# A two-layer transformer kernel on eight cores: where weight casts, weight folding, small statistics and weight loads are placed

**Trace summary.** One profiled execution on the slowest core, in us unless ns is written; L12 is line 12 of the kernel. 1 busy time (PEld: TensorE's weight loads), 2 busy tenths in 40 slices (PEclk: granted clock), 3 DMA queues, 4 the chain that ended last, 5 costly groups with the idle time before them and its releaser, 6 DMA issues.

```text
span 4340.2 us, 45815 instructions; the slowest of 8 cores (4296.7 to 4340.2 us)
## 1 busy us (share of the span) xinstructions
PE 3411.5 (79%) x16411; PEld 1414.8 (33%) x16736; DVE 2637.4 (61%) x4777; ACT 2032.6 (47%) x2339; POOL 906.7 (21%) x868
## 2 busy tenths in 40 slices
PE   4888946787999945548998467899897379978997
PEld 1333322232333312223443123333332134433443
DVE  5666457666644458865555676655444466586457
ACT  1111113466777726662333135667784255436443
POOL 2222200000011003225565000000000123234333
PEclk8878767899999968778999689999998689989999
DMA  5111021113111044426566111111101500031004
GB/s 171 49 49 59 15 92 49 49 59 85 58 48 48 31 133 144 140 76 172 177 176 181 53 62 51 44 44 40 39 20 38 197 25 25 15 135 50 1 1 146
DMA packets 93476, 330.50 MB, mean 76 GB/s; under 512 B 12416, under 2 KB 16000, under 8 KB 88384
## 3 DMA queue, kind: packets, MB, share of 16 engines
q1 hardware_dynamic: 93248, 327.56, 22.9%
HBM read 228.94 MB, written 98.57 MB: 75 GB/s over the span
## 4 chain that ended last, share of the span: by engine, by line
PE 52%; DVE 35%; ACT 6%; DMA 3%; issue 3%; SPq 0%; POOL 0%; DVEq 0%; POOLq 0%; ACTq 0%; another core or an unknown queue 0%
PE pp L764 8%; PE pp L649 8%; PE pp L790 8%; DVE s_rcp L830 6%; PE pp L853 6%; PE pp L654 5%; PE pp L1316 4%; PE pp L807 3%; PE pp L1271 3%; ACT f_yg L1303 2%; PE pp L633 1%; DVE s_bst L859 1%; DVE s_y L860 1%; DVE s_x L866 1%; DVE f_r L1295 1%
## 5 line engine op out<-in xcount | busy, mean ns | idle before, releaser
L773 ACT ACTIVATE s_probs<-pp,s_negM 128x1024 bf16<-128x1024 f32 (+2 forms) x1152 | 1141.7, 1040 | 772.8 <-PE pp L764 765.2
L790 PE MATMUL pp<-s_probs,s_v 128*128 128x512 bf16 (+3 forms) x2271 | 667.5, 376 | 91.8 <-DVE s_feat L832 78.5
L764 PE MATMUL pp<-s_q,s_kT 128*128 128x512 bf16 (+3 forms) x2219 | 664.9, 380 | 31.2 <-DMA s_q<-qspill 17.0
L830 DVE RECIPROCAL s_rcp<-pp 128x512 f32<-128x512 f32 x128 | 429.7, 3357 | 126.3 <-PE pp L827 122.2
L780 POOL TENSOR_SCALAR_AFFINE_SELECT s_probs<-s_probs 128x256 bf16<-128x256 bf16 x256 | 107.9, 422 | 1682.8 <-ACT s_probs L773 1671.2
L853 PE MATMUL pp<-s_wq,s_feat 128*128 128x512 bf16 x1003 | 290.4, 439 | 153.2 <-DVE s_rcp L830 96.1
L1271 PE MATMUL pp<-f_h,f_w 128*128 128x512 bf16 x1501 | 364.3, 390 | 16.1 <-ACT f_h L1246 13.9
L807 PE MATMUL pp<-s_probs,ones 128*32 128x512 bf16 (+4 forms) x2302 | 247.1, 384 | 126.1 <-DVE s_lo L820 124.3
L790 PEld LDWEIGHTS pp<-s_probs,s_v 128*128 128x128 bf16 x2304 | 225.3, 101 | 355.9 <-DVE s_feat L832 91.6
L1281 POOL TENSOR_TENSOR f_sq<-f_yg 128x512 bf16<-128x512 bf16 x192 | 210.6, 1097 | 579.4 <-ACT f_yg L1276 573.3
L764 PEld LDWEIGHTS pp<-s_q,s_kT 128*128 128x128 bf16 x2304 | 195.7, 102 | 323.9 <-issue 128.3
(11 more groups left out here) (182 smaller groups left out, 5168.4 us busy)
## 6 DMA issues: line engine op xcount, KB each, us to landing
s_x<-x SPq DMA_DIRECT2D x64, 512.0 KB, 4.0
xbuf<-s_x SPq DMA_DIRECT2D x64, 512.0 KB, 2.6
s_fqi<-qwT SPq DMA_DIRECT2D x48, 512.0 KB, 5.1
s_fsc<-scT SPq DMA_DIRECT2D x48, 512.0 KB
qspill<-s_qst SPq DMA_DIRECT2D x16, 1024.0 KB, 7.1
s_q<-qspill SPq DMA_DIRECT2D x16, 1024.0 KB, 4.9
m_x<-xbuf SPq DMA_DIRECT2D x32, 512.0 KB, 5.0
xbuf<-m_x SPq DMA_DIRECT2D x32, 512.0 KB, 2.6
```

What stands on the lines that cost most here:

```text
L764: s_tok[i] = PE(lambda e, kc=kc, q0=q0, c0=c0, b=b, h=h, qt=qt: e.matmul(PS[b][:, c0:c0 + 512 - q0], S.kT[:, h, kc * 128:(kc + 1) * 128], ...
L773: tok = AC(lambda e, b=b, w=w, sl=sl, h=h, qt=qt: e.activation(S.probs[:, sl, 0:w], PS[b][:, 0:w], AF.Exp, bias=S.negM[:, h, qt:qt + 1], s ...
L790: tok = PE(lambda e, kc=kc, q0=q0, c0=c0, sl=sl, h=h, po=po, first=first, last=last: e.matmul(po[:, q0:512], S.v[:, kc, h * 128:(h + 1) * ...
L830: r = DV(lambda e: e.reciprocal(S.rcp[:, k, :], MISC), t)
```

**Old kernel.**

| what | value |
|---|---|
| three timed runs | 4516.64 us median, 4347.83 to 4528.47 |
| the profiled execution | 4341.71 us, span 4340.2 us (slowest of 8 cores, 4296.7 to 4340.2) |
| PE busy | 3411.5 us, 79% |
| DVE busy | 2637.4 us, 61% |
| ACT busy | 2032.6 us, 47% |
| POOL busy | 906.7 us, 21% |
| HBM traffic | 330.50 MB, 76 GB/s over the span |
| chain that ended last | PE 52%, DVE 35%, ACT 6%, DMA 3%, issue 3% |

**Computes.**

```python
x = L0_attn_x                                            # (8, 4096, 1024) f32, one item per core
# layer 0
x = x + _layernorm(_L0_attn_ref(_layernorm(x), gamma0, w_qkv0, w_out0))
x = x + _layernorm(_L0_ffn_ref(_layernorm(x), rhs))      # int8-quantised x @ rhs, rescaled
# layer 1
x = x + _layernorm(_L1_attn_ref(_layernorm(x), gamma1, w_qkv1, w_out1))
x = x + _layernorm(_L1_ffn_ref(_layernorm(x), ...))      # three residual blocks, below

def _attn_ref(x, gamma, w_qkv, w_out):                   # 8 heads of 128
    xn = x / max(norm(x), 1e-12) * 32 * gamma
    q, k, v = split(xn @ w_qkv.T)
    return causal_softmax(q * 128**-0.5 @ k.T) @ v @ w_out.T

def _L1_ffn_ref(h, ...):
    for blk in range(3):
        y = qlora(h, 2*blk)                              # h @ (q/7.5-1)*scale + bias + low rank
        y = gelu(layernorm(y) * ln_gamma + ln_beta)
        h = qlora(y, 2*blk + 1) + h
```

**Change tried.** In layer 0's first phase the casts of the Q and V weights are written one at a time behind the first 16 groups of chunk 0, where before they all stood ahead of the first group; the weight loads are issued in another order. The statistics of the token tiles take their square roots on ScalarE in place of an integer-seeded iteration of 14 VectorE instructions, and the output groups use a shorter iteration. In the middle function one eviction goes from VectorE to ScalarE. Folding begins four generator steps later, has one more step in each chunk, and its bias means go to the softmax part. In the last stage matrix 0 is requested first, matrix 1 after the first four tiles, the rest at given slots; tiles are prepared in other slots; the first block is worked in pairs of token groups.

```diff
@@ fold_weights
-    for i in range(3):            # bias rows: load, mean, centred bias
-        d = DMA(S.fqf[:, i % 2, :], brow[...].broadcast_to([128, D]), ...)
-        ...
     load_q(0)
     load_q(1)
+    for _ in range(4):
+        yield None
     for n in range(6 * NF):
         dequant(n)
         yield stg_free
@@ new generator, run as emit_attn(..., side=centre_biases) in layer 1
+def centre_biases(p, M, S, io, free):
+    for i in range(3):
+        d = DMA(S.rb[:], io["brow"][2 * i:2 * i + 1, :].broadcast_to([128, D]), "rb", rb_free, *free)
+        yield
+        rb_free = DV(lambda e: e.reduce_sum(S.fws[:, 0:1], S.rb[:], axis=AX.X), d)
+        DV(lambda e: e.tensor_scalar(S.fws[:, 1:2], S.fws[:, 0:1], 1.0 / D, None, ALU.mult))
+        DV(lambda e, i=i: e.tensor_scalar(M.bc[:, i, :], M.bcol[:, 2 * i, :], S.fws[:, 1:2], None,
+                                          ALU.subtract), ("dc", p.dc))
@@ emit_attn, prep_stats
-        DV(lambda e: e.tensor_scalar(r8[:, 0:2], S.mv[:, :, 1], 1e-5, None, ALU.add))
-        DV(lambda e: e.tensor_copy(r8[:, 2:4], S.mv[:, :, 1]))
-        rsqrt(r8, y8, S.t8, 4)
-        ...
+        AC(lambda e: e.activation(r8[:, 0:2], S.mv[:, :, 1], AF.Sqrt), d)
+        a = AC(lambda e: e.activation(r8[:, 2:4], S.mv[:, :, 1], AF.Sqrt, bias=M.epscol[:]), d,
+               ("vc", p.vc))
+        DV(lambda e: e.reciprocal(y8[:, 0:2], r8[:, 2:4]), a)
         DV(lambda e: e.tensor_mul(r8[:, 0:2], r8[:, 0:2], y8[:, 0:2]))
+        DV(lambda e: e.tensor_scalar(r8[:, 0:2], r8[:, 0:2], 32.0, 1e-12, ALU.mult, ALU.max))
+        DV(lambda e: e.reciprocal(r8[:, 0:2], r8[:, 0:2]))
+        DV(lambda e: e.scalar_tensor_tensor(cf[:, :, 1], r8[:, 0:2], 32.0, y8[:, 0:2], ALU.mult,
+                                            ALU.mult))
@@ emit_attn, weights of layer 0
-        load_w(0, D, range(4))
+        load_w(0, D, range(8))
         prep_stats(0)
-        load_w(0, D, range(4, 8))
         transposes(0)
         transposes(1)
+        load_w(1, 0, range(8))
         prep_stats(2)
         transposes(2)
         transposes(3)
-        wk_ok = cast_w(0, S.wk, gc, "va")
-        load_w(1, 0, range(8))
+        for fi in range(NF):
+            cast_w(0, fi, "va"[fi % 2])
         load_w(2, 2 * D, range(4))
-        load_w(2, 2 * D, range(4, 8), *wk_ok)
-        wq_ok = cast_w(1, S.wq, S.gq, "ag")
-        wv_ok = cast_w(2, S.wv, gc, "vg")
+        load_w(2, 2 * D, range(4, 8), *w_ok[0].items())
@@ emit_attn, behind each group's eviction
-            if g % 2 == 0:
+            if made is None and C == 0 and g < 16:
+                cast_w(1 + g // 8, g % 8, "ag"[g % 2] if g < 8 else "vg"[g % 2])
+                cast_all = [x for w in w_ok for x in w.items()]
+            if g % 2 == 0 or g == 23:
                 kt_free = next(extra, kt_free)
@@ emit_attn, out_group
-            DV(lambda e: e.tensor_scalar(S.r8[:, 0:1], S.mv[:, 0, 1:2], 1e-5, None, ALU.add))
-            rsqrt(S.r8, S.y8, S.t8, 1)
+            rsqrt_eps(DV, S.mv[:, 0, 1:2], S.y8[:, 0:1], S.t8[:, 0:1], S.t8[:, 1:2])
@@ emit_mid, Q
-        qT_tok[t] = F["trq"][i] = DV(lambda e: e.tensor_copy(Z.qT[:, i, :, :], TRQ[i]), tok,
+        qT_tok[t] = F["trq"][i] = AC(lambda e: e.activation(Z.qT[:, i, :, :], TRQ[i], AF.Copy), tok,
                                      F["qT"][i])
@@ emit_f1
-    for i in range(6):
-        w_ready[i] = DMA(F.w[i][:], wfold[i], f"fw{i}")
-        if i == 0:
-            b5_in = DMA(F.b5f[:], brow[5:6, :].broadcast_to([64, D]), "fb5")
+    load_w(0)
     for t in range(4):
         pro_stats(t)
         pro_transpose(t)
-    for t in range(4, 16):
-        at(2 * (t - 4) - 4, lambda t=t: pro_stats(t))
-        at(2 * (t - 4) + 1, lambda t=t: pro_transpose(t))
+    for t, s in zip(range(4, 16), (1, 3, 5, 7, 12, 17, 22, 27, 30, 33, 36, 39)):
+        at(s - 4, lambda t=t: pro_stats(t))
+        at(s, lambda t=t: pro_transpose(t))
+    load_w(1)
+    b5_in = DMA(F.b5f[:], brow[5:6, :].broadcast_to([64, D]), "fb5")
+    for i, s in ((2, 9), (3, 25), (4, 41), (5, 57)):
+        at(s, lambda i=i: load_w(i))
@@ emit_f1, order of the units
+            for part in ([(0, 1), (2, 3)] if batch == blk == 0 else [(0, 1, 2, 3)]):
+                units += [(kind, batch * 4 + g, blk) for kind in (1, 2) for g in part]
```

More of the change, by code:

```diff
@@ L289, in rsqrt_eps, with quantise_rhs @@
     return tok
-def quantise_rhs(p, S, io, free):
+def quantise_rhs(p, M, S, io, free):
     rhsT, rhs, rrow, rq = io["rhsT"], io["rhs"], io["rrow"], io["rq"]
@@ L324, in fold_weights @@
 def fold_weights(p, M, S, io):
-    qwT, scT, laN, lbT, brow, wfold = (io[k] for k in ("qwT", "scT", "laN", "lbT", "brow", "wfold"))
+    qwT, scT, laN, lbT, wfold = (io[k] for k in ("qwT", "scT", "laN", "lbT", "wfold"))
     PE, DV, AC, GP, DMA = engine_queues(p)
@@ L344, in fold_weights @@
     load_lora(0)
-    for i in range(3):
[L346 to L351, removed]
     def load_q(n):
@@ L402, in fold_weights @@
         yield stg_free
+def centre_biases(p, M, S, io, free):
+    PE, DV, AC, GP, DMA = engine_queues(p)
+    rb_free = None
+    for i in range(3):
[5 more added lines that the diff above has]
+                                          ALU.subtract), ("dc", p.dc))
 class AttnMem:
@@ L488, in emit_attn @@
     PE, DV, AC, GP, DMA = engine_queues(p)
[L490 to L502, removed]
     pf = [t[:] for t in M.pf]
@@ L530, in prep_stats @@
                     S.bst[:, i, hf, :], xs[:, hf * 512:(hf + 1) * 512]), x_in[t0 + i])
-            DV(lambda e, i=i: e.bn_aggr(S.mv[:, i, :], S.bst[:, i, :, :]))
+            d = DV(lambda e, i=i: e.bn_aggr(S.mv[:, i, :], S.bst[:, i, :, :]))
         r8, y8, cf = S.r8, S.y8, S.cf
-        DV(lambda e: e.tensor_scalar(r8[:, 0:2], S.mv[:, :, 1], 1e-5, None, ALU.add))
-        DV(lambda e: e.tensor_copy(r8[:, 2:4], S.mv[:, :, 1]))
-        rsqrt(r8, y8, S.t8, 4)
[L536 to L539, removed]
+        AC(lambda e: e.activation(r8[:, 0:2], S.mv[:, :, 1], AF.Sqrt), d)
+        a = AC(lambda e: e.activation(r8[:, 2:4], S.mv[:, :, 1], AF.Sqrt, bias=M.epscol[:]), d,
+               ("vc", p.vc))
+        DV(lambda e: e.reciprocal(y8[:, 0:2], r8[:, 2:4]), a)
         DV(lambda e: e.tensor_mul(r8[:, 0:2], r8[:, 0:2], y8[:, 0:2]))
-        DV(lambda e: e.tensor_scalar(cf[:, :, 1], r8[:, 0:2], 32.0, None, ALU.mult))
+        DV(lambda e: e.tensor_scalar(r8[:, 0:2], r8[:, 0:2], 32.0, 1e-12, ALU.mult, ALU.max))
+        DV(lambda e: e.reciprocal(r8[:, 0:2], r8[:, 0:2]))
+        DV(lambda e: e.scalar_tensor_tensor(cf[:, :, 1], r8[:, 0:2], 32.0, y8[:, 0:2], ALU.mult,
+                                            ALU.mult))
         for i in (0, 1):
@@ L575, in load_w, with cast_w @@
                               f"sw{m}{fi}", *waits)
[L577 to L593, removed]
+    def cast_w(m, fi, eng):
+        wb, g = ((S.wk, gc), (S.wq, S.gq), (S.wv, gc))[m]
+        src = stage(m, fi)
+        if eng == "v":
+            tok = DV(lambda e: e.tensor_scalar(wb[:, fi, :], src[:], g[:, fi:fi + 1], None, ALU.mult),
+                     w_in[m, fi], gq_ok)
+        elif eng == "a":
+            tok = AC(lambda e: e.activation(wb[:, fi, :], src[:], AF.Copy, scale=g[:, fi:fi + 1]),
+                     w_in[m, fi], gq_ok)
+        else:
+            tok = GP(lambda e: e.tensor_scalar(wb[:, fi, :], src[:], g[:, fi:fi + 1], 0.0, ALU.mult,
+                                               ALU.add), w_in[m, fi], gq_ok)
+        w_ok[m][tok[0]] = tok[1]
+    w_ok = [{}, {}, {}]
     if made is None:
@@ L604, in emit_attn @@
         transposes(3)
-        wk_ok = cast_w(0, S.wk, gc, "va")
-        load_w(1, 0, range(8))
+        for fi in range(NF):
+            cast_w(0, fi, "va"[fi % 2])
         load_w(2, 2 * D, range(4))
-        load_w(2, 2 * D, range(4, 8), *wk_ok)
-        wq_ok = cast_w(1, S.wq, S.gq, "ag")
-        wv_ok = cast_w(2, S.wv, gc, "vg")
-        cast_all = wk_ok + wq_ok + wv_ok
+        load_w(2, 2 * D, range(4, 8), *w_ok[0].items())
     extra = side_A(p, M, S, io) if side_A else iter(())
     kt_free = None
+    cast_all = []
     grp_free = [None] * 4
@@ L644, in emit_attn @@
             ng += 1
-            wb, wt = ((S.wk, wk_ok), (S.wq, wq_ok), (S.wv, wv_ok))[g // 8]
+            wb, wt = ((S.wk, S.wq, S.wv)[g // 8], w_ok[g // 8].items())
             o = g % 8
@@ L873, in emit_attn @@
     N = len(steps)
-    more = side(p, S, io, (A_mm, wo_ok)) if side else iter(())
+    more = side(p, M, S, io, (A_mm, wo_ok)) if side else iter(())
     emit_S(0)
@@ L1384, in emit_f1, with load_w @@
     load_xp(1)
-    for i in range(6):
+    def load_w(i):
         w_ready[i] = DMA(F.w[i][:], wfold[i], f"fw{i}")
-        if i == 0:
-            b5_in = DMA(F.b5f[:], brow[5:6, :].broadcast_to([64, D]), "fb5")
+    load_w(0)
     DV(lambda e: e.memset(F.s32[:], 1.0 / 32.0))
@@ L1414, in emit_f1, with hook @@
     load_xf(1)
-    u = 0
+    units = []
     for batch in range(2):
-        gs = [batch * 4 + k for k in range(4)]
```

(15 more changed lines are left out.)

**Estimate beforehand.** Each part was priced by the TensorE idle time it could remove at stage starts and waits, with VectorE bounding the middle function: 24 + 30 + 26 + 18 + 12 + 37 = 147 us off 4341.7, so 4195 us, range 4130 to 4375.

**Outcome.** Run time went down by 3.5%.

The changed kernel runs at 0.9647 of the time of before, with a 95% interval of 0.9611 to 0.9684, so 3.2 to 3.9% faster. The profiled execution took 4188.34 us against 4341.71 us before. The medians of all timed runs, 4255.86 and 4432.24 us, hold runs in which one half of the chip had a lower clock; the ratio leaves those out.

The account below looks back on a forecast made before the run.

Parts of the forecast that it names:

- the two terms for VectorE's chains: Shorter statistics chain ahead of the maxima in the projections, 30 us; shorter output-group chain in the softmax parts, 26 us.
- the other four: Casts in the first phase 24 us, middle function 18 us, folding 12 us, last stage 37 us.
- 24 us for the casts: First phase, 40 to 80 us: casts between groups take away 24 us of TensorE's idle time.
- 30 us for the maxima: Line 633 matmuls wait 46.8 + 16.2 us for maxima behind VectorE's statistics chain; shortening it returns about half, 30 us.
- Idle time in the window: Pricing at stage starts and TensorE waits: each part gains the idle time it can take away; casts 24 us.
- Output groups, forecast 26 us: About 2 us of small VectorE instructions go: 16 us in eight tail tiles of both layers, some 10 inside softmax parts.
- on the path only at the tail: Output groups' saving lies on the path in the eight tail tiles of both layers, 16 us; some 10 us elsewhere.
- Middle function, forecast 18 us: Its product waits 110.3 us for an eviction in VectorE's queue; VectorE bounds it, so removed work gives about 18 us.
- Folding, forecast 12 us: Matmuls wait 17.9 us for the low-rank factors; beginning folding later saves about 12 us.
- Last stage, forecast 37 us: At its start matrices stand ahead of token tiles; requesting one saves 32 us, wider-spaced preparation 5 more.
- The strongest way to the other side: New ScalarE-VectorE hand-overs and pairs return gains of middle, maxima and output groups: about 4290 us, within 2% (chance 0.11).

**Why the prediction was right in its total and wrong in most of its terms.**

The forecast was a sum of 147 us, 4195 us, from six terms. The profiled execution took 4188.34 us. The total came out by luck: the two terms for VectorE's chains (30 and 26 us) were too small by about as much as the other four (24, 18, 12 and 37 us) were too large.

**The main cause** is the shortening of two chains of tiny VectorE instructions that stand, unbroken, in front of work TensorE waits for. With these two changes alone in the old kernel the ratio was 0.9650 (0.9629 to 0.9670), the same as with the whole change (0.9647); on the mean of the cores of one execution each they brought 137.6 of 157.2 us. The forecast had 56 us for the two.

*First projections, forecast 24 us for the casts and 30 us for the maxima; measured 81.5 us, start included, on the mean of the cores.* The prediction took half of TensorE's waits for the maxima and counted no more than waits. Two steps failed. The first is the casts: putting them back ahead of the first group cost only 4.4 us. The wait of 18.8 us they caused went, but was mostly replaced by 7.0 us for the first tiles, now behind more weight traffic, and 6.2 us for the casts' own results. "Idle time in the window" was taken as gain, without asking what would be waited for next. The second is the maxima: with only the square roots put back on VectorE the mean span of the cores rose by 72 us (4156.9 to 4229.2 us; ratio to before 0.9806). These are the projections on core 4, before and after (window, length, busy us and instructions of TensorE, its weight loads, VectorE, ScalarE and GpSimd, granted clock, DMA share, GB/s):

```profile
35.60:551.10 515.50, 409.46 (x1912) 183.97 (x1912) 311.62 (x653) 84.10 (x137) 143.60 (x140) 0.90 0.18 64
37.10:474.20 437.10, 392.26 (x1893) 178.57 (x1894) 256.35 (x415) 85.93 (x163) 151.02 (x137) 0.95 0.20 70
```

TensorE's idle time fell from 106.0 to 44.8 us, 61.2 us, of which the waits for the maxima alone are 48.0 us (79.4 to 31.4); half of the waits was too little. Its busy time fell by a further 17.2 us, which the prediction did not count: the granted clock rose from 0.90 to 0.95. On cores 0, 1, 6 and 7 of the kernel before the granted clock was lower still (0.81 in the projections of core 6) and TensorE was busy longer (448.2 us there, after 390.5); what lowered it on these four and not on the others stays open. The timeline of PE in the kernel before (core 4) shows one place where the clock is lower behind a wait; columns are start, length, instruction, and in brackets the idle time before it:

```profile
278.31 1.89 PE L649 MATMUL pp<-s_xnT,s_wq 128*128 128x512 bf16 x8
287.36 0.61 PE L633 MATMUL pp<-s_sq,ones 128*128 128x512 bf16 x1 [7.16 <-DVE s_qmax L638]
287.76 3.23 PE L649 MATMUL pp<-s_xnT,s_wq 128*128 128x512 bf16 x8
```

Eight matmuls take 1.89 us ahead of a wait of 7.16 us and 3.23 us behind it: most of them ran at the lower of the two clock levels, 1.2 in place of 2.4 GHz. The granted clock on this core from 120 to 470 us was 0.91 before and 0.96 after. The Trainium skill, TensorE: Matmul & The Clock Gate (Part 1), says that activity releases the clock and idleness lets it fall; this place in the trace agrees.

In these projections the blocking, and not the amount of VectorE work, is the mechanism. This was shown by keeping every instruction of the old chain and writing it in six pieces between the groups: ratio 0.9619 against 0.9806 in one piece, 63 us on the mean of the cores, with 653 VectorE instructions in these projections either way (305.6 and 312.5 us busy). The gain is mostly idle time: in the kernel before TensorE was idle 106.0 us of these projections on core 4 and busy 409.5 us; with the pieces it was idle 38.6 us and busy 415.8 us on core 4 (granted clock 0.91), and idle 53.4 us and busy 398.9 us on core 6 (0.94). Of this the casts between the groups, which this kernel keeps, are worth 4.4 us. ScalarE's square roots gained some 12 us more than the pieces (440.9 against 452.5 us on the mean). The Trainium skill, PSUM — Partial Sum Buffer (Engine vs sequencer instructions), calls the queues of ScalarE, VectorE and GpSimd strict first-in, first-out; the gain from pieces agrees with it.

*Output groups, forecast 26 us; measured 61.6 us in the two softmax parts.* With the 14-instruction iteration back, both gains vanished (1022.5 us against 992.2 in layer 1). The prediction had the saving per tile near 2 us and counted it only in the eight tail tiles, with 10 us for all others. Measured at the last tile it is 1.0 us (4.64 to 3.65 us): seven instructions fewer, but six of the eight that stay take 0.22 to 0.23 us where the old ones took 0.17. And it counts in all tiles: 61.6 us over 64 tiles is 0.96 us each. The step that failed is "on the path only at the tail". That heads' row sums and reciprocals wait behind a tile's chain in the same queue inside the softmax part, too, is read from TensorE's waits: those for the two in layer 0 are 113.0 us with the old iteration (core 2) and 91.7 us with the new (core 4). No kernel with this chain in pieces was run.

*Middle function, forecast 18 us; measured none* (352.8 us before, 353.3 after, 352.6 with the eviction back on VectorE). The prediction said that only removed work counts, and priced it at 18 us over 16 pairs of tiles, more than a microsecond each. The step that failed is that the removed work comes off the round. The two copies take 1.49 us of VectorE. They went, but one steady round fell only from 20.95 to 20.46 us. Within it, a small product took 0.86 us in place of 0.16, another 0.63 in place of 0.33: together 1.00 us back, and 1.49 - 1.00 is the 0.49 us that was left. VectorE on core 4, three lines of the kernel before and two of the kernel after:

```profile
1696.01 1.49 DVE L1036 COPY m_qT<-pp 128x1024 bf16<-128x1024 bf16 x2
1703.84 0.33 DVE L1094 TENSOR_TENSOR m_l<-m_sv,m_sve 128x2 f32<-128x2 f32 x1
1705.89 0.16 DVE L1015 TENSOR_TENSOR m_ls<-m_amax,m_rstd 128x2 f32<-128x2 f32 x1
...
1595.52 0.63 DVE L1085 TENSOR_TENSOR m_l<-m_sv,m_sve 128x2 f32<-128x2 f32 x1
1597.85 0.86 DVE L1006 TENSOR_TENSOR m_ls<-m_amax,m_rstd 128x2 f32<-128x2 f32 x1
```

What took these last 8 us of 16 rounds at the ends of the function was not tried.

*Folding, forecast 12 us; measured none.* Layer 1's projections took 409.9 us before, 413.3 after, 410.6 with folding at its old place. The step that failed is that beginning later removes two thirds of the waits for the factors: they fell by 4.8 us only, from 17.9 to 13.1.

*Last stage, forecast 37 us; measured 30.8 at its beginning, of which part goes back.* Requesting one matrix ahead of the tiles does what was said: the first matmul comes 20.3 us into the stage, not 51.1. But with loads one by one and the old order, the rest of the stage grew from 909.2 to 922.0 us (medians); pairs and wider slots returned 6.5 of these 12.8 us. The likely cause is a new wait of the same kind. The last bias row, which stood behind matrix 0 in the old kernel, is now requested behind matrix 1, and its copy stands in VectorE's queue ahead of further tiles. The chain of waits of the kernel after (core 3) has it; that of before, on the same core, shows no wait for this row:

```profile
3238.38 3.36 DMA f_xp<-xbuf
3251.64 11.83 DMA f_b5f<-brow
3273.84 3.41 PE pp L1262 x8
```

A kernel with the bias row requested earlier was not run, so this cause is read from the trace and not shown by an experiment. Net on the median of the cores this stage gained about 25 us. On the slowest core even that was lost: cores 4 and 5 took some 28 us more in the rest of this stage, at a granted clock of 0.81 from 3750 to 3910 us (core 4) where core 0 had 1.00. In each of the three executions behind the ratio of the change, the slowest core (4184.4 to 4192.7 us) stands 27 to 36 us above the mean of its cores; with the casts put back one of three does (4193.2 us), with the chain in pieces none. What lowers the clock, and whether the change has a part in it, is not shown. So the gain of this stage shows in the mean of the cores, 4156.9 us against 4179.3 us with the two chains alone shortened, and not in the ratio, which goes by the slowest core.

The strongest way to the other side (hand-overs between ScalarE and VectorE giving back the gain, 4290 us) did not come about: in layer 0's projections VectorE waits for ScalarE's square roots 18.4 us in 16 waits (core 0), 1.15 us each. Even with the longest of those read here, 1.85 us, the stretch from the statistics to the prepared coefficients is 3.4 us, where the old one was 5.9 us.

**What to carry to other kernels.**

Where TensorE waits now and then for a short VectorE result, look for an unbroken chain of tiny instructions ahead of that result in the same queue: shorten it, move it, or simply write it in pieces between the groups, which here brought 63 us where moving it to ScalarE brought 72. Price such a chain in every tile, not only in the tail, and look at TensorE's busy time beside its waits, since matmuls at a lower clock cost too (17 us of 78 on core 4). Compare stage times only between cores of like granted clock. An idle window, on the other hand, is not a gain: ask which wait comes next (here 18.8 us of waiting turned into 13.2), and measure each stage on all cores between fixed marks, because terms that miss in both directions can add up to a right total.

**What the runs showed of the hardware.**

In these chains a VectorE instruction on 2 or 4 elements per partition often takes 0.16 or 0.17 us, but some take up to 1.00 us while GpSimd is at work, and they then end when GpSimd's instruction ends. From the timeline of the kernel before (core 4), in the middle of the old chain:

```profile
217.57 1.04 POOL L670 TENSOR_TENSOR s_sq<-s_qst 128x512 bf16<-128x512 bf16 x1 [0.90 <-ACT s_qst L668]
217.63 1.00 DVE L534 COPY s_r<-s_mv 128x2 f32<-128x2 f32 x1
...
219.52 1.04 POOL L670 TENSOR_TENSOR s_sq<-s_qst 128x512 bf16<-128x512 bf16 x1 [0.90 <-ACT s_qst L668]
219.67 0.90 DVE L501 TENSOR_TENSOR s_y<-s_y,s_t 128x4 f32<-128x4 f32 x1
```

and from the middle function of the kernel after (core 4):

```profile
1577.12 1.12 POOL L977 TENSOR_SCALAR s_wq<-s_x,s_gq 128x1024 bf16<-128x1024 f32 x1 [0.17 <-POOL s_wq L977]
...
1577.39 0.86 DVE L1006 TENSOR_TENSOR m_ls<-m_amax,m_rstd 128x2 f32<-128x2 f32 x1
```

217.63 + 1.00 and 217.57 + 1.04 us both give about 218.6 us; the other two pairs end together likewise (at about 220.6 and 1578.2 us). The reciprocal that started at 1577.19 us, with the same GpSimd instruction at work, took 0.17 us. A chain of small products and copies can thus be longer than its operations show, and its length can change when it or GpSimd's work moves in time. The Trainium skill, SBUF — State Buffer (Who interferes with whom), says that a VectorE instruction with two SBUF inputs, or a copy in a two-port mode, contends with a GpSimd instruction that reads SBUF, and that the later one blocks fully. These lines agree for the two products; whether the copy ran in such a mode the trace does not tell.
